# Spacing the 20 KB runs of own rows and of column groups 32 KB apart in HBM

### What does this kernel compute?

```python
def _L0_gnn_ref(x, adj, W, b):          # x 8192 x 256, adj 8192 x 8192
    deg = adj.sum(axis=1)
    dis = (deg + EPS) ** (-0.5)
    a_norm = dis[:, None] * adj * dis[None, :]
    h = a_norm @ x
    return h @ W.T + b
x = _layernorm(x + _L0_gnn_ref(x, adj, L0_gnn_W, L0_gnn_b), axis=-1)
```

### Which lines change?

The tensors own_colx and far_colx get 8192 values (32 KB) for each partition in place of 5120 (20 KB). The first 5120 are those of before, and the kernel reads these alone; the rest holds zeros. The destinations in SBUF, the sizes, the order and the waits stay as they are.

```diff
-    own_colx = nc.dram_tensor("own_colx", [OWN_LOADS, P, OWN // OWN_LOADS, COLX], F32, kind="ExternalInput").ap()
-    far_colx = nc.dram_tensor("far_colx", [FAR // TOGETHER, P, TOGETHER * COLX], F32, kind="ExternalInput").ap()
+    own_colx = nc.dram_tensor("own_colx", [OWN_LOADS, P, N], F32, kind="ExternalInput").ap()
+    far_colx = nc.dram_tensor("far_colx", [FAR // TOGETHER, P, N], F32, kind="ExternalInput").ap()
...
-                sp.dma_start(own[:, i * per:(i + 1) * per, :], own_colx[i, :, :, :]).then_inc(own_in[i], 16)
+                sp.dma_start(own[:, i * per:(i + 1) * per, :], own_colx[i, :, 0:per * COLX].rearrange("p (t c) -> p t c", c=COLX)).then_inc(own_in[i], 16)
...
+def widened(a):
+    import numpy as np
+    wide = np.zeros(a.shape[:2] + (N,), np.float32)
+    wide[:, :, 0:a.shape[2]] = a
+    return wide
...
-            "own_colx": np.ascontiguousarray(
-                colx[own].reshape(OWN_LOADS, OWN // OWN_LOADS, P, COLX).transpose(0, 2, 1, 3)),
-            "far_colx": np.concatenate(
+            "own_colx": widened(colx[own].reshape(OWN_LOADS, OWN // OWN_LOADS, P, COLX).transpose(0, 2, 1, 3)
+                                .reshape(OWN_LOADS, P, -1)),
+            "far_colx": widened(np.concatenate(
                 [part[far].reshape(FAR // TOGETHER, TOGETHER, P, -1).transpose(0, 2, 1, 3)
-                 .reshape(FAR // TOGETHER, P, -1) for part in (columns, x_panels)], axis=2),
+                 .reshape(FAR // TOGETHER, P, -1) for part in (columns, x_panels)], axis=2)),
```

### What does the profiler show before the change?

One profiled execution on the slowest core, in us unless ns is written; L12 is line 12 of the kernel. 1 busy time (PEld: TensorE's weight loads), 2 busy tenths in 40 slices (PEclk: granted clock), 3 DMA queues, 4 the chain that ended last, 5 costly groups with the idle time before them and its releaser, 6 DMA issues.

```text
span 826.8 us, 3045 instructions; the slowest of 8 cores (824.7 to 826.8 us)
## 1 busy us (share of the span) xinstructions
PE 360.9 (44%) x612; PEld 155.8 (19%) x612; DVE 281.1 (34%) x195; ACT 256.1 (31%) x307; POOL 193.4 (23%) x136
## 2 busy tenths in 40 slices
PE   0205353345243352643352534425433526259875
PEld 0102121112121111211121211102111102134354
DVE  0154243234233332432432423423323324243344
ACT  0033233233232332332432423323323323253344
POOL 0892211220320312112203112122022031250001
PEclk9956576676667576676876675767657665769998
DMA  8999999999999999999999999999999999999994
GB/s 261 342 341 338 341 332 341 341 345 347 341 344 346 345 341 345 346 341 346 348 345 347 346 346 347 343 339 344 348 347 347 349 350 344 344 339 338 348 347 143
DMA packets 19891, 278.47 MB, mean 337 GB/s; under 512 B 2208, under 2 KB 2336, under 8 KB 3488
## 3 DMA queue, kind: packets, MB, share of 16 engines
q1 hardware_dynamic: 19440, 277.49, 97.8%
q10 hardware_dynamic: 432, 0.79, 0.4%
HBM read 277.22 MB, written 1.05 MB: 337 GB/s over the span
## 4 chain that ended last, share of the span: by engine, by line
DMA 89%; DVE 8%; issue 1%; PE 1%; SPq 0%; ACT 0%; POOLq 0%; POOL 0%; another core or an unknown queue 0%; DVEq 0%; ACTq 0%
DMA row_ring<-rows 89%; DVE sums L360 8%; PE ps L480 1%; DVE res_mean L378 0%; SPq L216 0%; POOLq L97 0%; POOL rstd L290 0%; SPq L221 0%; DVE res_mean L380 0%; DVEq L359 0%; ACT row_ring L304 0%; SPq L229 0%; ACT res L339 0%; SPq L228 0%
## 5 line engine op out<-in xcount | busy, mean ns | idle before, releaser
L433 PE MATMUL ps<-col_ring 128*128 128x512 f32 x424 | 304.6, 886 | 418.6 <-ACT col_ring L314 418.6
L360 DVE TENSOR_REDUCE sums<-row_ring 128x1 f32<-128x2048 f32 (+2 forms) x115 | 256.5, 2230 | 494.5 <-DMA row_ring<-rows 494.5
L304 ACT ACTIVATE row_ring<-row_ring 128x2048 f32<-128x2048 f32 (+2 forms) x115 | 214.5, 1865 | 516.6 <-DMA row_ring<-rows 516.5
L433 PEld LDWEIGHTS ps<-col_ring 128*128 128x128 f32 x424 | 119.0, 295 | 602.9 <-issue 602.9
L255 POOL TENSOR_TENSOR col_sum<-col_sum,col_ring 128x1024 f32<-128x1024 f32 x56 | 131.0, 2339 | 201.4 <-DMA col_ring<-far_colx 200.4
L259 POOL TENSOR_TENSOR dis<-deg,minus_half 128x1 f32<-128x1 f32 x56 | 32.7, 584 | 400.0 <-DVE deg L366 400.0
L433 PE MATMUL ps<-own 128*128 128x512 f32 x64 | 27.6, 593 | 0.0
L314 ACT ACTIVATE col_ring<-col_ring,dis 128x256 f32<-128x256 f32 x53 | 26.1, 493 | 0.3 <-POOL dis L259 0.3
L304 ACT ACTIVATION_READ_ACCUMULATOR row_ring<-row_ring 128x1 f32 x115 | 21.4, 186 | 0.0
L443 PE MATMUL ps<-wt_sb,xt_sb 128*128 128x256 f32 x12 | 4.7, 569 | 36.2 <-DVE wt_sb L351 36.2
L304 ACT ACT_TABLE_LOAD x1 | 1.3, 1283 | 45.5 <-DMA row_ring<-rows 45.5
(11 more groups left out here) (37 smaller groups left out, 45.7 us busy)
## 6 DMA issues: line engine op xcount, KB each, us to landing
row_ring<-rows SPq DMA_DIRECT2D x111, 2048.0 KB, 22.9
col_ring<-far_colx SPq DMA_DIRECT2D x13, 2560.0 KB, 29.5
own<-own_colx SPq DMA_DIRECT2D x2, 2560.0 KB, 17.3
col_ring<-far_colx SPq DMA_DIRECT2D x1, 2176.0 KB, 26.9
row_ring<-rows SPq DMA_DIRECT2D x1, 1024.0 KB, 18.0
out<-res SPq DMA_DIRECT2D x4, 256.0 KB, 2.7
row_ring<-rows SPq DMA_DIRECT2D x1, 512.0 KB, 13.1
row_ring<-rows SPq DMA_DIRECT2D x2, 256.0 KB, 5.0
```

What stands on the lines that cost most here:

```text
L304: act.activation(part, part, ACT.Copy, accum_out=sums[:, j, 1 + 2 * c:2 + 2 * c])\
L360: dve.tensor_reduce(sums[:, j, 2 + 2 * c:3 + 2 * c], row_ring[:, n % SLOTS, width // 2:width], AX_X, ALU.add).then_inc(dve_summed, 1)
L433: ins = pe.matmul(h_ps(h, i), x[:, h * P:(h + 1) * P], columns[:, i * BANK:(i + 1) * BANK], start=first, stop=last)
```

### What were the times without the change?

| | |
|---|---|
| median of 3 runs | 830.84 us (829.99 to 831.19) |
| the profiled execution: time, span of its slowest core | 828.37 us, 826.8 us |
| spans of the eight cores | 824.7 to 826.8 us |
| mean granted TensorE clock, die 0 and die 1 | 0.716, 0.715 of full speed |
| busy: PE, DVE, ACT, POOL | 44%, 34%, 31%, 23% of the span |
| read from HBM, mean rate | 277.22 MB, 337 GB/s |
| DMA packets on the core | 19891 |
| chain of waits that ended last | 89% DMA row_ring<-rows |
| row chunks | 111 of 2048 KB, 22.9 us from issue to landing |
| column groups | 13 of 2560 KB, 29.5 us; 1 of 2176 KB, 26.9 us |
| own loads | 2 of 2560 KB, 17.3 us |

### What happened to the run time?

About level: a run takes 0.38% more time than it did.

The kernel with the change takes 834.12 us, the median of 8 runs (832.63 to 835.05); the kernel before takes 831.06 us in 8 runs (829.99 to 832.66). The ratio is 1.0038, with a 95% interval of 1.0027 to 1.0049: slower by 3.1 us. That is clear of noise, though small.

What follows compares the result with a forecast made beforehand. The prediction took transfers to bound the kernel end to end. With +0.2 us for the touched groups and own loads (from 0 to +2.5) and no gain at the start, it forecast 831.0 us, no change, range 827.8 to 835.0.

Steps and rivals of the forecast that it cites:

- the bound: Whole kernel: transfers bound it end to end, the main queue filling 97.8% of the DMA engines' span; only byte rate counts.
- the step from rows to groups: Column groups: at the rate of the already spaced rows, 7.72 us each against 7.56; sum 0 to +2.5 us, taken +0.2.
- the bound that had been set: Column groups loaded with the new spacing: each would cost at most 0.16 us more, at the rows' rate of 340 GB/s.
- The guess about the start: From 5 to 25 us: no gain, 304 GB/s includes small loads; if 20 KB spacing were the cause, 2.1 us back.
- The way to a slower time: Groups: aligned runs meet in memory across eight cores, 304 GB/s, 8.62 us each, 17 us more, 848 us; no separate chance.

### Why was the prediction right on the bound and wrong on the step from rows to groups?

**The main cause.** With its 20 KB runs 32 KB apart, a column group that is loaded beside row chunks takes longer: a 20 KB packet of groups 2 to 12 (numbered from 0) lasts 990.8 ns in place of 949.7. Eleven groups of 128 packets on 16 engines make 41.1 ns x 1408 / 16 = 3.6 us, and the kernel became 3.1 us slower (ratio 1.0038, 1.0027 to 1.0049). With the runs of the groups from 2 on alone 32 KB apart the ratio was 1.0051 (1.0033 to 1.0069); with those of the own loads and the first two groups alone, it was 0.9982 (0.9970 to 0.9994). On their chip that is +4.3 and -1.5 us, together +2.8, and the whole change measured 1.0034 there, +2.9 us. So the later groups are the place of the loss. Their mean packet does not give its size to the microsecond: with them alone spaced, their packets grew from 966.9 to 1000.8 ns, 3.0 us by the same sum against 4.3 measured.

**The bound was read rightly.** The prediction said that the transfers bound the kernel from end to end and that only the rate of bytes counts. The main queue fills 97.4% of the DMA engines' span after the change, the chain is 88% row transfers, and the 3 us are found in transfers. The Trainium skill's HBM Reference, section Specifications (TRN2), says that the two cores of a pair share a domain's bandwidth, about 358 GB/s each. The traces of this case agree in size: 337 GB/s for a core before, 334 after.

**The step that failed was the comparison with the rows.** The prediction said that the rows already have the new spacing and run at the old rate, so a group would cost 0 to 0.16 us more and all of it 0 to 2.5 us, of which it took +0.2. It took the spacing alone as what decides. The packets show that the rows are no guide. They take 760 ns, 21.6 bytes per ns. A consecutive group had the same 21.6 (20480 / 949.7), and a spaced one has 20.7 (20480 / 990.8). A group therefore costs 41.1 x 128 / 16 = 0.33 us more, twice the bound that had been set. Rows and groups differ in the length of a run (16 KB of each 32 KB, against 20), in the size of a transfer and in their place in SBUF; which of these makes the difference was not tested. The loss is not even among the groups either: every third one, groups 4, 7 and 10, takes 84 ns more a packet, the other eight 25 ns. Those three share a slot of the ring in SBUF and lie 12 MB apart in HBM, and no run parts the two. The chances named no change as the likeliest at 0.60, and slower by over 0.2%, which came, at 0.25. The measured 834.12 us lies inside the range, 0.9 us from its upper end, and that is in part luck: the forecast had neither the loss of the later groups, +4.3 us when they alone were spaced, nor the gain of 1.5 us at the start that took some of it back.

**The guess about the start was off by a small gain.** The prediction said that nothing is gained at the start, as the low rate there comes from small loads mixed in. In fact the start changes a great deal, and its net effect is a gain of 1.5 us: from 5 to 25 us the slowest core moves 324 GB/s in place of 304 (mean of the eight cores 320 and 309), but eight of its sixteen DMA engines run ten microseconds ahead of the other eight by the first row chunk (mean of the cores: 38.6 and 49.4 us, against 43.8 and 44.5 before). The chain's first stretch is 3.9 us longer, and 3.4 with only the start spaced. Spaced at the start alone, the kernel wins this back beside the rows: their 16 KB packets take 768.9 ns against 772.3, 3.4 ns x 14213 / 16 = 3.0 us in all. Whether the split is what shortens them is not shown. I had at first taken the split for the cause of the loss: with the whole change the last engine lands the first row chunk 4.8 us later than before, and the last row chunk still 4.7 us later (means of the cores). It is not the cause: with only the start spaced the split is there, and that kernel was 0.2% faster than the one before.

**The way to a slower time had the right sign and the wrong size.** The prediction said that runs at multiples of 32 KB might meet on the same part of the memory and fall to 304 GB/s, 848 us. The packets lost 4% of their rate, not the 11% that 304 against 340 GB/s would be. Whether the runs meet in one part of the memory was not shown. What the runs exclude: the gaps themselves (with runs 36 KB apart the packets took 964 ns, against 967 to 973 consecutive, and the kernel was not slower, ratio 0.9981), the place of the groups (consecutive groups 4 MB apart, ratio 1.0001), and a clash with rows of equal spacing (rows at 36 KB, groups at 32 KB: 997 ns, ratio 1.0035). A common place modulo 32 KB is not enough either, since runs 64 KB apart have it too and their packets took 974 ns. The Trainium skill's page DMA: Bandwidth & Descriptors, section Latency and other measured facts, says that row pitches at large powers of two, measured from 512 KiB up, lower the rate of copies between tensors in HBM, and that 4 KiB of padding on a pitch of 4 MiB restores it; it infers an aliasing of memory channels, which it calls not verified. With 4 KB more than 32 KB between the starts of runs, the loss went away here as well. But here the loss is there at 32 KB already, and at 64 KB it is smaller (974 ns, ratio 1.0015 with an interval that holds 1), so between these two the larger power of two is not the worse one. Why 32 KB is worse than 64 KB stays open.

### What carries over to other kernels?

When a kernel is bound by transfers, a layout that moves no byte more can still cost time, and one stream's rate does not vouch for another with the same spacing: 760 ns packets of rows said nothing of the 41 ns that the groups lost. Time more than one spacing before a layout is chosen: for these groups 32 KB cost 4% of the packet rate beside rows, while 36 KB and consecutive runs cost nothing. Consecutive is not always the best either: the rows, stored without gaps, made the kernel 0.78% slower. And look at the whole span before a cause is named: the most striking difference of the two traces, the engines ten microseconds apart, was not what made the kernel slower.

### What did the runs show of the hardware?

The sixteen DMA engines of a core can part in two halves. In the three traces that load all of the own rows and groups with runs 32 KB apart, and in that where only the start is spaced so, eight engines land the first row chunk 9.3 to 10.9 us ahead of the other eight in the mean of the cores, and it is so on three chips. It is not certain on a core: of the 32 cores of these traces, one had its halves 0.9 us apart and one 4.4 us, the others 9.2 to 11.8 us. With 36 KB, with 64 KB and with consecutive runs the halves are 0.7 to 1.0 us apart. A core's rate over the first 45 us does not fall with the split. Row packets were 1.6 to 3.4 ns shorter with it than in the kernel before on the same chip, though on a chip with no trace of the kernel before they were as short (767.8 ns) without a split. Which engines form the halves is not to be seen in the traces.

The chip matters more than the change: on the chip of the first comparison the kernel before takes 831.1 us and its row packets 760 ns, on the three others 842.3 to 842.6 us, with row packets of 772 ns on the one where that kernel was traced. The ratio of the change held, 1.0038 and 1.0034.

Storing the rows chunk by chunk, without gaps, made the kernel 0.78% slower (0.59% to 0.97%), with row packets as long as before. That was not expected and is not explained.
